# When TensorE may turn the first gathered rows, in a decoder layer with routed experts

### What is the reference?

```python
xf = x.reshape(-1, D)                       # 4096 x 256
scores = xf @ router_w.T
top_v, top_i = jax.lax.top_k(scores, 2)
routing_w = jax.nn.softmax(top_v, axis=-1)
out = jnp.zeros_like(xf)
for e in range(8):
    w_e = jnp.sum(jnp.where(top_i == e, routing_w, 0.0), axis=-1)
    h = jax.nn.gelu(xf @ expert_w1[e].T, approximate=False)   # 1024 wide
    out = out + h @ expert_w2[e].T * w_e[:, None]
```

### What does the change do?

TensorE's wait for the 32 low parts moves from ahead of the first lot into `products`, for the first two lots that multiply by `w_up`; so the first rows can be turned before it. The last but one of the 32 low parts, made after the words before, is now made ahead of VectorE's wait for the table's products on TensorE.

```diff
             keep_running(12, ident)
             pe.wait_ge(routed, 2)
             pe.wait_ge(past_made, 9)
-            pe.wait_ge(w_low_made, 4 * N_EXP)
...
             def products(s, u, e_up, e_down):
 
                 if e_up is not None:
+                    if not past(s, 2):
+                        pe.wait_ge(w_low_made, 4 * N_EXP)
                     pe.wait_ge(rows_low, s)
...
+            low_part(N_EXP - 1, 1, 0)
             dve.wait_ge(routing_products, 3)
             n_slot = 0
...
             nc.vector.tensor_copy(slot_word, word_sum).then_inc(past_made, 1)
-            low_part(N_EXP - 1, 1, 0)
             low_part(N_EXP - 1, 1, 1)
```

### Where does the old version spend its time?

One profiled execution on the slowest core, in us unless ns is written; L12 is line 12 of the kernel. 1 busy time (PEld: TensorE's weight loads), 2 busy tenths in 40 slices (PEclk: granted clock), 3 DMA queues, 4 the chain that ended last, 5 costly groups with the idle time before them and its releaser, 6 DMA issues.

```text
span 1128.1 us, 25019 instructions
## 1 busy us (share of the span) xinstructions
PE 951.6 (84%) x8131; PEld 767.9 (68%) x8132; DVE 804.1 (71%) x1151; ACT 486.6 (43%) x1149; POOL 724.0 (64%) x469
## 2 busy tenths in 40 slices
PE   9984099999999999788878479999999999999960
PEld 5542099888888888666656367777777777777740
DVE  5898999999999998648888854444454454445435
ACT  3686534444555555445666323232233223322325
POOL 4587899999999999501000345666666676667532
PEclk9998599999999999999999779999999999999995
DMA  3272102212212212487675512222222222222227
GB/s 107 70 129 36 65 25 71 65 51 70 64 52 70 63 53 70 177 291 269 210 236 168 174 38 39 44 46 42 47 42 42 46 46 43 42 47 42 33 30 297
DMA packets 69917, 100.24 MB, mean 89 GB/s; under 512 B 9249, under 2 KB 51681, under 8 KB 68929
## 3 DMA queue, kind: packets, MB, share of 16 engines
q1 hardware_dynamic: 53968, 81.04, 22.6%
q0 software_dynamic: 15904, 18.66, 10.4%
HBM read 73.82 MB, written 26.25 MB: 89 GB/s over the span
## 4 chain that ended last, share of the span: by engine, by line
PE 45%; POOL 18%; issue 18%; DVE 10%; ACT 4%; DMA 3%; SPq 1%; POOLq 0%; DVEq 0%; ACTq 0%
PE psum L798 18%; PE psum L806 11%; POOL mid L1268 10%; PE psum L808 5%; PE psum L601 2%; POOL arena L1273 2%; DVE arena L1633 2%; POOL arena L1259 2%; PE psum L790 2%; PE psum L685 2%; POOL arena L1279 2%; ACT arena L1179 1%; PE psum L604 1%; PE psum L734 1%; DMA sum_dram<-arena,mid 1%
## 5 line engine op out<-in xcount | busy, mean ns | idle before, releaser
L798 PEld LDWEIGHTS psum<-arena 128*128 x3408 | 239.6, 98 | 74.6 <-issue 8.8
L798 PE MATMUL psum<-arena 128*128 128x128 f16 x3408 | 286.6, 220 | 4.0 <-issue 2.6
L621 PE MATMUL psum<-consts,mid 128*128 128x128 f32 x2108 | 245.0, 277 | 46.1 <-POOL mid L1268 46.1
L621 PEld LDWEIGHTS psum<-consts,mid 128*128 128x128 f32 x2108 | 240.0, 193 | 55.9 <-issue 42.5
L1268 POOL TENSOR_TENSOR mid<-arena 128x2304 f32<-128x2304 f32 (+1 forms) x62 | 251.3, 4075 | 9.3 <-POOL arena L1259 7.6
L806 PE MATMUL psum<-arena 128*128 x568 | 215.1, 380 | 4.8 <-DVE arena L1780 1.2
L1347 POOL DMA_INDIRECT sum_dram<-arena,mid x71 | 140.8, 1983 | 43.0 <-issue 19.8
L1789 DVE SCALAR_TENSOR_TENSOR arena<-psum,arena 128x256 f32<-128x256 f32 x71 | 34.3, 484 | 186.3 <-ACT arena L1151 162.4
L1151 ACT ACTIVATE arena<-psum,arena 128x256 f32<-128x256 f32 x71 | 33.6, 473 | 296.4 <-PE psum L808 296.4
L1472 DVE TENSOR_REDUCE arena<-mid 128x272 f32<-128x4624 f32 x32 | 158.8, 4963 | 1.2 <-ACT mid L952 1.2
L808 PE MATMUL psum<-arena 128*128 x568 | 154.8, 273 | 0.0
(11 more groups left out here) (199 smaller groups left out, 1482.3 us busy)
## 6 DMA issues: line engine op xcount, KB each, us to landing
arena<-w_t SPq DMA_DIRECT2D x64, 256.0 KB, 2.8
arena<-w_t SPq DMA_DIRECT2D x16, 1024.0 KB, 10.6
arena<-x SPq DMA_DIRECT2D x32, 128.0 KB, 2.1
arena<-x_dram SPq DMA_DIRECT2D x8, 512.0 KB, 5.1
arena<-ctx_t SPq DMA_DIRECT2D x8, 512.0 KB, 6.0
arena<-ctx SPq DMA_DIRECT2D x8, 512.0 KB, 6.8
x_dram<-mid SPq DMA_DIRECT2D x8, 512.0 KB, 3.3
arena<-sum_dram SPq DMA_DIRECT2D x8, 512.0 KB, 7.2
```

The costliest lines, as they stand in the source:

```text
L621: last = nc.tensor.matmul(psum[:, u, c * P:(c + 1) * P], av_prod[half][:, w, c * P:(c + 1) * P], ident, start=(a + w == 0 and c == 0), sto ...
L798: last = nc.tensor.matmul(dst, block_of(w, e, 0, c * F + j * P, P), x[:, u, c * P:(c + 1) * P], start=(k == 0 and c == 0), stop=(k == 2 an ...
```

### How fast was the old version?

| | |
|---|---|
| time, median of 3 runs | 1134.2 us (1132.31 to 1134.26) |
| the profiled execution's own time | 1129.99 us |
| its span in the profile | 1128.1 us |
| TensorE matmuls (PE) | busy 951.6 us, 84% |
| VectorE (DVE) | busy 804.1 us, 71% |
| GpSimd (POOL) | busy 724.0 us, 64% |
| ScalarE (ACT) | busy 486.6 us, 43% |
| the lots, stretch 760 to 900 us | PE busy 134.16 of 140.00 us, granted clock 1.00 |
| the lots, stretch 900 to 1090 us | PE busy 182.40 of 190.00 us, granted clock 1.00 |

### What was predicted before the run?

VectorE was taken to set the pace up to the first lot, TensorE through the lots. Starting 2.5 us earlier was worth 2.5 us, or about 1.7 at half clock, giving 1131.9 us, range 1129.0 to 1134.3.

### Faster or slower?

Change in run time: -0.21%.

| | before | after |
|---|---|---|
| time, median of 20 runs each | 1133.11 us (1130.59 to 1135.44) | 1130.93 us (1128.75 to 1132.62) |
| the profiled execution's own time | 1129.99 us | 1130.97 us |
| its span | 1128.1 us | 1129.2 us |

The ratio of after to before is 0.9979, with a 95% interval of 0.9971 to 0.9988: by this ratio 2.4 us less, between 1.4 and 3.3 us; the two medians differ by 2.2 us.

The account below looks back on a forecast made before the run.

Parts of the forecast that it names:

- Both low parts leave TensorE's path, and the first products start 2.5 us earlier: Between table and first lot: rows turned at about 660.3, first products near 662.4 instead of 664.91, 2.5 us earlier.
- The moved low part fits into the wait, with at most 0.1 us for the table: In VectorE's 1.30 us wait ahead of the table's copy: a part of about 1.3 us fits or pushes the table 0.1 us.
- An earlier first product moves the end by as much: In the lots, TensorE is busy over nine tenths, so the end should move by the full 2.5 us.
- The clock's rise: Around the first lots: if it moves with the first products, 2.5 us stay; at the same moment, about 1.7 us.
- The idle time still reached past the fall: Ahead of the first rows: TensorE's idle time, now ending near 660.3, still outlasts the clock's fall soon after 659.2.
- Were the fall escaped, some 3 us more would be saved: Ahead of the first lots: with no fall to half clock, some 3 us more than the forecast gain.
- 2.5 us that become 1.7: In the first lots: if the clock rises at the same moment, time won at half clock is worth about 1.7 us.
- 10 us that cost 3.3: In the first lots: a further 10 us at half clock loses about 3.3 us, leaving 1135.1 us; slower by over 0.2%: 0.09.

Follow-up runs that it names:

- the kernel with the added wait: Kernel before with four more VectorE instructions behind the last low part, for which TensorE waits ahead of the first lot; 1142.59 us against 1133.63, ratio 1.0079.

### Why was the prediction right, and where a step missed?

The main cause: the first lot's products start 2.50 us earlier after the routing's table (7.94 us instead of 10.44), because TensorE no longer waits for two instructions of VectorE, of 2.68 us together, between the last word of the table and the first gathered rows. The end takes that over nearly whole: counted from the table, the span is shorter by 2.17 us, and the timed median fell from 1133.11 to 1130.93 us (ratio 0.9979, 0.9971 to 0.9988).

- **Both low parts leave TensorE's path, and the first products start 2.5 us earlier: right.** After the change the last word ends at 662.51 and the rows are turned at 663.52, and TensorE's idle time ahead of them is 3.06 us, where it was 5.65.
- **The moved low part fits into the wait, with at most 0.1 us for the table: right.** VectorE's copy of the table begins 1.24 us after the table's last products begin, before 1.25.
- **The wait is worth more than the moved part, and they overlap.** The prediction priced only the sum. With the wait moved alone the first product with the second weights comes 1.96 us earlier, with the low part moved alone 1.23, with both 2.43, counted from the table in one trace of each. With the wait alone VectorE becomes the later one: it splits the first rows only after both low parts, 0.23 us later for the first products than with both changes.
- **An earlier first product moves the end by as much: right.** It was argued from TensorE's busy share of over nine tenths in the lots. With 9.25 us more work for VectorE ahead of the first lot, the first products came 9.28 us later, the end 9.01 us later counted from the table, and the timed kernel took 9.0 us more (ratio 1.0079, 1.0054 to 1.0104). The busy share alone would not have shown it; the run does, for a later start, and the change itself for an earlier one.
- **The clock's rise.** The prediction left open whether it follows the first products. Here it did: counted from the end of the table's last products it came 3.2 us earlier (669.68 less 657.74 against 669.60 less 654.47). In the six profiled executions it came 2.7 to 5.6 us after the first products, so one execution does not say by how much it moves. The idle time still reached past the fall, as forecast. The rise before was misread as 669.4; a granted clock of 0.70 between 669 and 670 puts it at 669.60, and nothing else hangs on it.
- **"Were the fall escaped, some 3 us more would be saved": this step is not borne out.** The term that was mis-sized is the price of the half clock: by the prediction's own numbers, 2.5 us that become 1.7 and 10 us that cost 3.3, about a third of the stretch. With eight more filler products the stretch at half clock was halved, 3.4 us instead of 6.8; the lots' last product ended 0.34 us earlier, and the end stayed where it was, 471.61 us behind the table against 471.46. The first two lots' products took 8.70 us before, 8.91 with the change and 9.14 with the filler, in traces with 10.2, 6.8 and 3.4 us at half clock: in those lots' products the half clock cost nothing that can be seen; what full clock did shorten is the turning of the first rows, 0.65 us instead of 1.11, and with the filler the first products came 0.25 us earlier (7.69 instead of 7.94). The register instructions that go with the products, 124 ns apart in the median, span 8.5 to 9.0 us of these lots in all six traces; that they set the pace is read from the times and not shown by a run without them. A full escape was not reached in any run. The term stood outside the sum of the 2.5 us, so the forecast did not suffer from it.

The Trainium skill, in "TensorE: Matmul & The Clock Gate", section "Part 1: The HAM clock gate", says that products of 128 columns go out every 107 ns or so while the clock is throttled and every 56 ns when it is released. This case's traces agree: before the change the first 48 products, nearly all at a granted clock of 0.50, start 107 ns apart in the median, and products of later lots, at 1.00, 56 ns.

The time given, 1131.9 us, lies 1.0 us over the measured median; that comes from the kernel before, which took 1133.11 us when it was measured again, instead of 1134.2. The forecast difference, 2.3 us, was met with 2.4 by the ratio and 2.2 by the medians. How the 2.3 was weighed from 2.5 and 1.7 was not worked out, so its last tenths are luck.

### What carries over to other kernels?

Put a wait where the data is first needed, not at the head of the stage: turning the gathered rows needs no weights, and by that alone the first products came 2.27 us earlier. When two moves take the same work off one path, do not add up what each is worth alone; find out which engine becomes the later one. Before you give a stretch at half clock a price, see whether the products wait for the clock at all: here a stretch half as long left the first two lots no faster. And compare two profiles from an anchor just ahead of the change, since what comes before may differ by more than the change is worth.

### What did the runs show that was not expected?

The stretch ahead of the change, whose code is the same in all six kernels, ended at very different moments in the profiled executions: the table's last products began between 653.26 us (before) and 659.85 us (the kernel with the added wait), a spread of 6.6 us, while from there to the end the kernels differ as their edits say. By their spans alone the changed kernel looked 1.1 us slower than before, though it is 2.4 us faster.

The moment at which the granted clock fell to half also varied: 2.2 us after the last filler product before the change, 2.4 after it, 4.8 with the low part moved alone, where TensorE had turned the first two lots' rows shortly before, but also 4.4 with the added wait, where it had done nothing since. In these traces that moment did not follow from the length of the idle time alone.
